# One raw buffer fewer, one staging buffer more in the weight quantization of a ternary feed-forward layer

### Which function is being tuned?

```python
def _bitlinear(x, w):
    scale = jnp.mean(jnp.abs(w))
    q = jnp.round(jnp.clip(w / (scale + EPS), -1.0, 1.0))
    deq = q * scale
    return x @ deq.T
gate = _bitlinear(hidden_states, w_gate)   # w_gate, w_up: 11008 x 4096
up = _bitlinear(hidden_states, w_up)
out = _bitlinear(gate * up, w_down)        # w_down: 4096 x 11008
```

### What was edited?

Gate and up get a second bf16 staging buffer per half slice, which takes the second comparison's result; before, it was written over the raw f32 data. There are six staging buffers instead of five, and every half slice, of down too, moves on by three of them. There are three raw f32 buffers instead of four: two for gate and up, one for down. The line that frees a raw buffer, `qraw_free[slq] = (vd, t_q)`, stays.

```diff
-    qw_s = [Sem(es, nc, f"qw{i}") for i in range(5)]
+    qw_s = [Sem(es, nc, f"qw{i}") for i in range(6)]
-    qst_free = [(vd, 0)] * 5
+    qst_free = [(vd, 0)] * 6
-    qraw = [esQ.enter_context(nc.sbuf_tensor(f"qraw{i}", [128, QF], F32)) for i in range(4)]
-    qstage = [esQ.enter_context(nc.sbuf_tensor(f"qst{i}", [128, QF], BF16)) for i in range(5)]
+    qraw = [esQ.enter_context(nc.sbuf_tensor(f"qraw{i}", [128, QF], F32)) for i in range(3)]
+    qstage = [esQ.enter_context(nc.sbuf_tensor(f"qst{i}", [128, QF], BF16)) for i in range(6)]
...
-                slq = 2 + qci2[0] % 2
+                slq = 2
...
-            stb = qsti[0] % 5
-            sto = (qsti[0] + 1) % 5
-            qsti[0] += 2
+            stb = qsti[0] % 6
+            sta = (qsti[0] + 1) % 6
+            sto = (qsti[0] + 2) % 6
+            qsti[0] += 3
...
-                P.op(eng, lambda e, slq=slq: e.tensor_scalar(
-                    qraw[slq][:], qraw[slq][:], rm_ap, 0.5, ALU.mult, ALU.is_gt),
-                    inc=esem, waits=[(esem, esem.n)])
-                t_q = P.op(eng, lambda e, slq=slq, stb=stb, sto=sto: e.tensor_tensor(
-                    qstage[sto][:], qraw[slq][:], qstage[stb][:], ALU.subtract),
+                t_a = P.op(eng, lambda e, slq=slq, sta=sta: e.tensor_scalar(
+                    qstage[sta][:], qraw[slq][:], rm_ap, 0.5, ALU.mult, ALU.is_gt),
+                    inc=esem, waits=[(esem, esem.n), qst_free[sta]])
+                t_q = P.op(eng, lambda e, sta=sta, stb=stb, sto=sto: e.tensor_tensor(
+                    qstage[sto][:], qstage[sta][:], qstage[stb][:], ALU.subtract),
                     inc=esem, waits=[(esem, esem.n), qst_free[sto]])
                 qst_free[stb] = (esem, t_q)
-                praw_mark = (esem, t_q)
+                qst_free[sta] = (esem, t_q)
+                praw_mark = (esem, t_a)
```

### Where does the old version spend its time?

One profiled execution on the slowest core, in us unless ns is written; L12 is line 12 of the kernel. 1 busy time (PEld: TensorE's weight loads), 2 busy tenths in 40 slices (PEclk: granted clock), 3 DMA queues, 4 the chain that ended last, 5 costly groups with the idle time before them and its releaser, 6 DMA issues.

```text
span 13699.9 us, 88517 instructions; the slowest of 8 cores (13428.4 to 13699.9 us)
## 1 busy us (share of the span) xinstructions
PE 7641.5 (56%) x32899; PEld 3300.6 (24%) x33560; DVE 4568.9 (33%) x3127; ACT 2076.4 (15%) x1370; POOL 356.6 (3%) x584
## 2 busy tenths in 40 slices
PE   0000000033333333333894999984999885999995
PEld 0000000011111111111331444331444332444432
DVE  6767777655555555555001000001101001010001
ACT  0555555211111111112001000001000001000001
POOL 0000000000000000000000000000000000000000
PEclk9555555566666666666996899997999997999997
DMA  8878787967777677777543344454444453444443
GB/s 278 274 248 278 260 282 261 242 241 252 253 246 259 242 258 247 257 245 261 136 134 125 126 149 152 133 129 132 152 152 154 125 123 133 144 151 154 137 134 116
DMA packets 620292, 2663.13 MB, mean 194 GB/s; under 512 B 130774, under 2 KB 139096, under 8 KB 381276
## 3 DMA queue, kind: packets, MB, share of 16 engines
q1 hardware_dynamic: 445824, 2164.46, 47.2%
q0 software_dynamic: 83520, 371.23, 7.9%
q10 hardware_dynamic: 90524, 121.74, 3.4%
HBM read 2319.53 MB, written 320.86 MB: 193 GB/s over the span
## 4 chain that ended last, share of the span: by engine, by line
PE 48%; DMA 29%; DVE 14%; issue 3%; ACT 3%; SPq 1%; ACTq 1%; DVEq 0%; POOL 0%; POOLq 0%
PE ps_g L596 19%; PE ps_u L606 18%; PE ps_d L658 12%; DMA qr<-qg_c 10%; DMA qr<-qd_c 8%; DVE qst L504 3%; DMA prb<-wg 3%; DMA prb<-wu 3%; DMA prb<-wd 2%; DVE qst L497 2%; DVE qraw L501 2%; DVE parts L242 1%; DMA prb<-wq 1%; ACTq L567 1%; SPq L57 1%
## 5 line engine op out<-in xcount | busy, mean ns | idle before, releaser
L596 PE MATMUL ps_g<-x1tg,qr 128*128 128x512 bf16 x10789 | 2648.6, 404 | 3173.0 <-DMA qr<-qg_c 2604.2
L658 PE MATMUL ps_d<-qr,inter 128*128 128x512 bf16 x10788 | 2496.2, 382 | 307.2 <-DMA qr<-qd_c 215.3
L606 PE MATMUL ps_u<-x1tg,qr 128*128 128x512 bf16 x10786 | 2466.2, 384 | 12.5
L596 PEld LDWEIGHTS ps_g<-x1tg,qr 128*128 128x128 bf16 x11008 | 1125.8, 103 | 4654.6 <-issue 3598.2
L658 PEld LDWEIGHTS ps_d<-qr,inter 128*128 128x128 bf16 x11008 | 1024.3, 98 | 1779.1 <-issue 727.1
L606 PEld LDWEIGHTS ps_u<-x1tg,qr 128*128 128x128 bf16 x11008 | 1088.7, 99 | 1336.2 <-issue 161.0
L283 PE MATMUL ps_qkv<-wcomb,xt 128*128 128x384 bf16 x512 | 119.8, 409 | 2156.4 <-DMA xt<-x0t 1877.6
L692 ACT ACTIVATE r<-r,sm 128x4096 f32<-128x4096 f32 x16 | 59.3, 3707 | 6968.2 <-DVE sm L689 6968.2
L669 DVE TENSOR_SCALAR t<-ps_d,rmbc 128x1024 bf16<-128x1024 f32 x64 | 82.2, 1284 | 2740.5 <-PE ps_d L658 2735.4
L616 DVE CAST sbg<-ps_g 128x512 bf16<-128x512 f32 x344 | 237.8, 691 | 2191.5 <-PE ps_g L596 2191.5
L619 DVE TENSOR_TENSOR inter<-sbg,ps_u 128x512 bf16<-128x512 bf16 x344 | 236.6, 688 | 2162.2 <-PE ps_u L606 2162.2
(11 more groups left out here) (74 smaller groups left out, 2007.7 us busy)
## 6 DMA issues: line engine op xcount, KB each, us to landing
qr<-qg_c SPq DMA_DIRECT2D x344, 1024.0 KB, 5.8
qr<-qu_c SPq DMA_DIRECT2D x344, 1024.0 KB, 5.8
qr<-qd_c SPq DMA_DIRECT2D x1376, 256.0 KB, 3.4
prb<-wg SPq DMA_DIRECT2D x172, 1024.0 KB, 10.1
prb<-wu SPq DMA_DIRECT2D x172, 1024.0 KB, 9.7
prb<-wd SPq DMA_DIRECT2D x172, 1024.0 KB, 9.3
qraw<-wg SPq DMA_DIRECT2D x172, 1024.0 KB, 17.5
qraw<-wu SPq DMA_DIRECT2D x172, 1024.0 KB, 7.8
```

The costliest lines, as they stand in the source:

```text
L596: lambda e, k=k, slg=slg, pg=pg: e.matmul(pg, qring[slg][:, k * 128:(k + 1) * 128], x1tg[:, k * PT:(k + 1) * PT], start=(k == 0), stop=(k ...
L606: lambda e, k=k, slu=slu, pu=pu: e.matmul(pu, qring[slu][:, k * 128:(k + 1) * 128], x1tg[:, k * PT:(k + 1) * PT], start=(k == 0), stop=(k ...
L658: lambda e, sl=sl, s=s, ts=ts, ch=ch: e.matmul(ps_d[:, ts * DQCH + ch * MMN:ts * DQCH + (ch + 1) * MMN], inter[:, s * PT + ts * 128:s * PT ...
```

### What were the times without the change?

| | us |
|---|---|
| time, median of 2 runs | 13621.78 (13548.52 to 13695.03) |
| the profiled execution's own time | 13701.42 |
| its span, on the slowest core | 13699.9 |
| busy: TensorE / VectorE / ScalarE | 7641.5 / 4568.9 / 2076.4 |
| VectorE, L504 (344 times) | 788.6 |
| VectorE, L519 (172 times) | 394.3 |

### Faster or slower?

Slower: a run takes 5.9% more time than it did.

The changed kernel takes 14433.45 us in the median, the kernel before, timed beside it, 13651.41 us. The ratio is 1.0591, with a 95% interval of 1.054 to 1.0643: slower by 5.9%. The time is that of the slowest core, and in some executions the cores of one die get a lower granted clock than the others and take longer (0.75 against 0.78 in one of the changed kernel): the ratio leaves those out, and the experiments are compared by their first pass.

A forecast was written before the change was run, and what follows sets the result against it. First pass over 86 slices taken as bound by a chain through three engines and one in-order load queue; per slice +19 - 8 - 2 = +9 us, times 86 about +800 on 13622; predicted 14430 us, range 14050 to 14850.

The forecast's parts named there:

- the held queue: First pass, load queue: down's second raw load waits for the first half's subtract, moving the qg_c load back about 19 us per slice.
- a faster landing of the read-back: First pass: with fewer transfers in flight, qg_c lands 9 instead of 17 us after its issue, -8 us per slice.
- the shorter subtracts: VectorE, L504: bf16 subtract takes 1.226 instead of 2.293 us; two of four lie before the wd loads, 2.1 us per slice.
- The later passes: Passes after the first over the weights: claimed untouched by the change.
- The strongest way to the other side: First pass: queue order costs nothing, only subtracts count, 180 us, time 13440 us; within 2% was given 0.07.
- the 46 us: Time of one weight slice in the first pass's middle 1800 us before the change, 46.2 us.

### Why was the prediction right?

The main cause of the slowdown is the raw buffer that the change takes from the down matrix. With that alone done to the kernel (one raw buffer instead of two, the old f32 subtract and the old staging ring kept) the first pass over the weights grew from 3846 to 4816 us, by 970 us; with all the rest of the change done and the second raw buffer kept it shrank to 3737 us. Both together cost 761 us. (In these kernels the activations are loaded without being transposed.) The change as it was made cost 750 us in the first pass and 782 us in the median time (14433.45 against 13651.41).

- The prediction said that the second half's load of down would wait for the first half's subtract, since a raw buffer is only released then, and hold up the read-backs of gate and up behind it in the one load queue. The trace shows just this: down's first load goes out at 5631.40 us, its subtract starts at 5646.52, and the second load and the gate read-back follow by 5649.42. From the first down load to the read-back of gate it was 1.2 us before and is 18.0 us now. The Trainium skill ("DMA: Bandwidth & Descriptors", "Anatomy of one DMA — SWDGE (gpsimd) path") says that DMA engines don't wait on semaphores; the issuing sequencer does, before it dispatches. The load queue's row agrees: its two down loads stretch over 17.82 us, where it was 1.00 us.
- The prediction added up, per slice, 19 us for the held queue, less 8 for a faster landing of the read-back, less 2 for the shorter subtracts. The sizes were near, with two errors that cancel. The queue was held 16.8 us longer, not 19, mainly since ScalarE could start on down's first half 10.6 us after its issue and not 12.7. The read-back's wait shrank by 6.1 us, from 17.2 to 11.1, not by 8, an estimate for which no row of the kernel before gave a size. The two subtracts on the chain gave 2.1 us, as said. The sum is 16.8 - 6.1 - 2.1 = 8.6 us a slice, +9 was forecast, and the slices of the middle stretch became 8.4 us longer (1800 / 33 - 1800 / 39). The slice shown is typical: in the median of the slices 21 to 75 (and of the 8 cores) the read-back is issued 1.2 us after the first down load before and 18.2 us now, lands 16.5 and 10.2 us after its issue, and the first down load follows the last product by 11.6 and 9.5 us. That the median time came within 4 us of the forecast 14430 is luck, since the two errors are some 2 us a slice each, 170 us in the whole pass.
- The price of the subtract with both operands bf16 was taken from another line of the same kernel, a bf16 multiply of the same shape with 1226 ns; it came out at 1226 ns. The Trainium skill ("VectorE: DVE Perf Modes", "The perf-mode tier table (the rule you actually need)") gives 1224 ns for 2048 bf16 elements of such an operation and 2293 ns for f32. The row with 1226 ns agrees; the old subtract, with one operand f32 and one bf16, took 2293 ns, the price given for f32. The faster subtract shortened the first pass by 109 us with the second raw buffer kept (3846 to 3737) and by 209 us without it (4816 to 4607), where its terms gave 180.
- The later passes were said to be untouched: from the first down product to the end the cores took 7048 us before and 6998 us after, in the median.
- The strongest way to the other side was that the queue's order costs nothing because the transfers set the 46 us. It did not come so, and it was not true of the kernel before either: with the read-backs merely issued ahead of down's loads, and both raw buffers kept, a slice took 43.2 us and the transfers ran at 272 instead of 251 GB/s.

One thing the forecast did not need, but a repair would: the held queue is the way on which the lost buffer's cost arrives in this order of loads, and another order only moves the cost. With the read-backs issued ahead of down's loads the changed kernel still took 4275 us for its first pass, 679 us more than the kernel before in the same order. TensorE then starts early. But down's first load now stands behind the read-backs, and ScalarE starts on it 19.7 us after its issue instead of 10.6. Load, two ScalarE operations and subtract of the first half, and then the same of the second half, run one after the other, and the second subtract stands ahead of the slice's product on VectorE, which works in program order: 50.7 us a slice. In the kernel's own order that second subtract was done 40.2 us after the last product and the product did not wait for it; the slice of 55.3 us was set by the held read-back. What costs in both orders is that the two halves of down can no longer overlap; the order decides which wait shows it. No order but these two was tried.

### What carries over to other kernels?

When a change pays for a faster operation with a buffer, look up when that buffer is released and what stands behind its load in the same in-order queue; here 1.07 us saved four times a slice stood against a wait of 17 us that a second buffer had hidden. And a change of order that takes one wait off the chain should be tried on the kernel before as a control: issuing the read-backs first gained 250 us there, so most of the 332 us that it gave back in the changed kernel said nothing about the change.

### What did the runs show of the hardware that was not expected?

The time of a 1 MB raw load of down went with what was issued ahead of it: in the changed kernel with the read-backs issued ahead of down's loads the second half, with no other load issued in the 26 us ahead of it, landed after 5.6 to 6.3 us (three slices of its chain, from 5203 to 5311 us), and the first half, behind two raw loads of up and the two read-backs issued in the 6 us ahead of it, after 18.5 and 19.5 us.

Loading the activations as they lie, in place of 128 transposing loads, gave some 76 us, though the trace had put 554.3 us of TensorE's idle time ahead of the last three passes on them. It still puts 463.9 us there with the plain loads. The timeline of ScalarE and TensorE in the kernel before with plain loads, between the first pass and the second, shows why:

```profile
7226.46 3.71 ACT L691 ACTIVATE r<-r,sm 128x4096 f32<-128x4096 f32 x1 [714.64 <-DVE sm L688]
...
7346.45 3.71 ACT L705 ACTIVATE r<-r,sm 128x4096 f32<-128x4096 f32 x1 [0.41 <-DVE sm L703]
7346.52 2.07 ACTq L567 DMA_DIRECT2D x1tg<-x1b_hbm  x4
...
7365.53 9.88 PE L595 MATMUL ps_g<-x1tg,qr 128*128 128x512 bf16 x32 [154.16 <-DMA x1tg<-x1b_hbm]
```

The loads of the next pass's activations stand in ScalarE's program behind the layer norm of the finished pass, whose first operation starts at 7226.46 and whose last one at 7346.45; only then, at 7346.52, are they issued. Of the 154.16 us that TensorE waits here, 120 lie between the first of these operations and the issue, and 19 between the issue and TensorE's start. A wait that ends with a transfer's landing need not be the transfer's.
